# Second attention: probability products as float32r pairs for the chunks of 512 columns

**Profiler page.** The page is one execution under the profiler, slowest core; times in us unless marked ns, Lnnn a source line. Parts: engine busy times, 40 slices in busy tenths (PEclk is TensorE's granted clock), DMA queues, the critical chain, the costliest instruction groups (busy, mean ns, idle before and its releaser), DMA issues. The chain is left out here.

```text
span 2260.9 us, 32665 instructions
## 1 busy us (share of the span) xinstructions
PE 1931.5 (85%) x10598; PEld 1543.1 (68%) x10599; DVE 1276.3 (56%) x2884; ACT 711.2 (31%) x1302; POOL 427.3 (19%) x404
## 2 busy tenths in 40 slices
PE   5988718888888992997997998984999999999996
PEld 4877618888888992555555555543778788788785
DVE  2566526666666566577676677563355355355353
ACT  2332202222222321453552553544222122122121
POOL 0033342222222003412312302101011011011010
PEclk9989859999999996999998999996999999999998
DMA  4112232222222113212321311205200000000000
GB/s 149 57 68 81 69 114 94 74 75 74 74 77 77 40 43 120 76 44 62 88 60 37 95 32 41 73 7 173 74 19 10 10 19 10 9 19 10 10 10 11
DMA packets 75538, 129.13 MB, mean 57 GB/s; under 512 B 9265, under 2 KB 58673, under 8 KB 73777
## 3 DMA queue, kind: packets, MB, share of 16 engines
q1 hardware_dynamic: 51040, 70.76, 9.7%
q0 software_dynamic: 14336, 47.50, 7.1%
q10 hardware_dynamic: 10064, 9.70, 1.2%
HBM read 80.49 MB, written 34.60 MB: 51 GB/s over the span
## 5 line engine op out<-in xcount | busy, mean ns | idle before, releaser
L1591 PE MATMUL mO<-mprob,mv 128*128 128x512 f32 (+3 forms) x768 | 333.3, 523 | 4.5 <-ACT mprob L1718 4.3
L1718 ACT ACTIVATE mprob<-mST 128x512 f32<-128x512 f32 (+3 forms) x384 | 183.3, 490 | 302.7 <-PE mST L1576 214.2
L1248 ACT ACTIVATE eh<-epsH,ebias 128x256 f32<-128x256 f32 x288 | 136.8, 475 | 407.0 <-PE epsH L1212 352.7
L192 PE MATMUL fmm<-fha,fh 128*128 128x512 f32 x1024 | 244.6, 398 | 12.1 <-ACT fh L287 6.6
L1853 DVE TENSOR_REDUCE mnmax<-mS 128x1 f32<-128x128 f32 (+7 forms) x256 | 188.0, 756 | 108.2 <-PE mS L1554 107.7
L192 PE MATMUL fmm<-fhb,fh 128*128 128x512 f32 x1024 | 242.0, 396 | 1.7 <-ACT fh L287 1.7
L1573 PE MATMUL mST<-mq_rows,mk_rows 128*128 128x512 f32 (+3 forms) x384 | 239.9, 635 | 3.0 <-DMA mq_rows<-mnmT_lo 3.0
L192 PEld LDWEIGHTS fmm<-fha,fh 128*128 128x128 f32 x1024 | 192.2, 189 | 64.5 <-ACT fh L287 7.1
L192 PEld LDWEIGHTS fmm<-fhb,fh 128*128 128x128 f32 x1024 | 191.5, 188 | 48.3 <-ACT fh L287 2.2
L327 ACT ACTIVATE fg<-fmm,fscl 128x512 f32<-128x512 f32 x128 | 88.0, 688 | 385.2 <-PE fmm L192 385.2
L277 POOL TENSOR_TENSOR fha<-fg,fha 128x512 fp32r<-128x512 f32 x64 | 82.5, 1290 | 603.9 <-ACT fha L297 603.9
(11 more groups left out here) (277 smaller groups left out, 4092.9 us busy)
## 6 DMA issues: line engine op xcount, KB each, us to landing
first_expert<-expert_weights_dram POOLq DMA_DIRECT2D x8, 2048.0 KB, 8.0
mchecked<-ffn_weights_dram SPq DMA_DIRECT2D x32, 352.0 KB, 3.0
fstaged<-ffn_weights_dram SPq DMA_DIRECT2D x20, 512.0 KB, 3.9
ex<-slots_dram SPq DMA_DIRECT2D x37, 256.0 KB, 2.6
results_dram<-ey ACTq DMA_DIRECT2D x37, 256.0 KB, 2.1
mq_rows<-mq_hi POOLq DMA_DIRECT2D x64, 128.0 KB, 2.6
axs<-xT_dram SPq DMA_DIRECT2D x4, 1024.0 KB, 7.1
axin<-x_dram SPq DMA_DIRECT2D x4, 1024.0 KB, 6.2
```

Of the source, the lines that this page charges most:

```text
L192: last = nc.tensor.matmul(ps, w, rhs[q][:, k, :], start=(k == 0 and q == 0), stop=(k == K - 1 and q == parts - 1))
L1248: nc.scalar.activation(h[:, m % 4], psH[m % 4][:], ACT.Relu, bias=bias[:, b, m:m + 1]).then_inc(h_act, 1)
L1591: nc.tensor.matmul(O[half][:, off:], v1[:, t, :], prob[c % 3][:, off:], start=(t == 0), stop=True, skip_group_check=(t > 0)).then_inc(pv_p ...
L1718: nc.scalar.activation(prob[c % 3][:, off:], ST[c % 2][:, off:], ACT.Exp).then_inc(ex, 1)
```

**Timings so far.**

| what | value |
|---|---|
| median of 3 runs | 2261.87 us (2261.5 to 2265.83) |
| the profiled execution's own time | 2262.59 us |
| its span in the trace | 2260.9 us |
| PE (TensorE) busy | 1931.5 us, 85% |
| PEld (weight loads) busy | 1543.1 us, 68% |
| DVE (VectorE) busy | 1276.3 us, 56% |
| ACT (ScalarE) busy | 711.2 us, 31% |
| POOL (GpSimd) busy | 427.3 us, 19% |
| check instructions (one a head) | 32, from 924.0 to 1505.0 us |

**Reference program.**

```python
k = x @ Wk
v = x @ Wv
q = jnp.einsum('btc,qcd->bqtd', x, Wq)
wei = jnp.einsum('bqtd,bsd->bqts', q, k) * scale
wei = jnp.where(causal, wei, -jnp.inf)
wei = jax.nn.softmax(wei, axis=-1)
out = jnp.einsum('bqts,bsd->btqd', wei, v)
out = out.reshape(b, t, -1)
return out @ Wp + bp
```

**Modification.** The six chunks of 512 columns get two exponentials, one in float32 and one written as float32r (`prob_hi`). GpSimd subtracts them (`prob_lo`), and TensorE multiplies both parts with float32r values: 32 columns of the high part of v, 32 of the low part, and ones. The six smaller chunks keep one float32 product. `weigh` now runs three chunks behind `scores_T`, across heads too, and there are four buffers. ScalarE copies 96 rows in one instruction to a staging tile, from which DMAs of the sync queue move three parts to `att`, `att_lo` and `sums`; VectorE adds the first two before it normalises. The stacking DMAs move from GpSimd's queue to the sync queue, and the gathers are spread among the subtractions.

```diff
+    RING, LAG = 4, 3
+        v1r = sb("v1r", [P, NT, P], F32R)
-        prob = [sb(f"prob{n}", [P, BANK]) for n in range(3)]
+        prob = [sb(f"prob{n}", [P, BANK]) for n in range(RING)]
+        prob_hi, prob_lo = ([sb(f"{part}{n}", [P, BANK], F32R) for n in range(RING)] for part in ("prob_hi", "prob_lo"))
+        stage = [sb(f"stage{n}", [3 * HD, SEQ]) for n in range(2)]
...
+        WHOLE = (1, 2, 3, 9, 10, 11)
+        SPLIT = [c for c in range(NCH) if c not in WHOLE]
+        NS = len(SPLIT)
-        TILES_AT = {1: (0, 1), 2: (2, 3), 3: (4, 5), 4: (6,), 5: (7,)}
+        TILES_AT = {1: (0, 1), 2: (2,), 3: (3,), 4: (4, 5), 5: (6,), 6: (7,)}
+        GATHER_AT = {0: (0, 1), 1: (2,), 2: (3,), 3: (4, 5), 4: (6,), 5: (7,)}
...
+        def wait_scores_read(eng, b, h, c):
+            if c in WHOLE:
+                eng.wait_ge(ex, PRIMED + NCH * (HEADS * b + h) + c + 1)
+            else:
+                eng.wait_ge(hi_done, PRIMED + NS * (HEADS * b + h) + SPLIT.index(c) + 1)
...
+            def unstage(b, h, half):
+                wait_alone(sp, o_used, PRIMED + HALVES * (HEADS * b + h) + half + 1)
+                rows = slice(h % PER * HD, (h % PER + 1) * HD)
+                cols = slice(half * BANK, (half + 1) * BANK)
+                for r, dst in enumerate((att, att_lo, sums)):
+                    sp.dma_start(dst[rows, h // PER, cols], stage[h % 2][r * HD:(r + 1) * HD, cols]).then_inc(att_in[half][h % 2], 16)
...
+            def low(b, h, c):
+                n = HEADS * b + h
+                half, t = chunks[c]
+                off = max(0, t - PER * half) * P
+                pool.wait_ge(hi_done, PRIMED + NS * n + SPLIT.index(c) + 1)
+                nc.gpsimd.tensor_tensor(prob_lo[c % RING][:, off:], prob[c % RING][:, off:], prob_hi[c % RING][:, off:],
+                                        ALU.subtract).then_inc(lo_done, 1)
...
                 if h == 0 and c < 2:
                     pe.wait_ge(v_done, PRIMED + 2 * (b + 1))
+                elif c < 2:
+                    wait_scores_read(pe, b, h - 1, c - 2 + NCH)
                 else:
-                    pe.wait_ge(ex, PRIMED + NCH * n + c - 1)
+                    wait_scores_read(pe, b, h, c - 2)
...
-                pe.wait_ge(ex, PRIMED + NCH * n + c + 1)
                 off = max(0, t - PER * half) * P
-                nc.tensor.matmul(O[half][:, off:], v1[:, t, :], prob[c % 3][:, off:], start=(t == 0), stop=True,
-                                 skip_group_check=(t > 0)).then_inc(pv_ps, 1)
+                if c in WHOLE:
+                    pe.wait_ge(ex, PRIMED + NCH * n + c + 1)
+                    last = nc.tensor.matmul(O[half][:, off:], v1[:, t, :], prob[c % RING][:, off:], start=(t == 0), stop=True,
+                                            skip_group_check=(t > 0))
+                else:
+                    pe.wait_ge(hi_done, PRIMED + NS * n + SPLIT.index(c) + 1)
+                    nc.tensor.matmul(O[half][:, off:], v1r[:, t, :], prob_hi[c % RING][:, off:], start=(t == 0), stop=True,
+                                     skip_group_check=(t > 0))
+                    pe.wait_ge(lo_done, PRIMED + NS * n + SPLIT.index(c) + 1)
+                    last = nc.tensor.matmul(O[half][:, off:], v1r[:, t, :], prob_lo[c % RING][:, off:], start=False, stop=True,
+                                            skip_group_check=True)
+                last.then_inc(pv_ps, 1)
...
-                    scores_T(b, h, 0)
                     for c in range(NCH):
-                        if c + 1 < NCH:
-                            scores_T(b, h, c + 1)
+                        scores_T(b, h, c)
...
-                        weigh(b, h, c)
+                        if h or c >= LAG:
+                            weigh(b, *divmod(NCH * h + c - LAG, NCH))
+                for c in range(NCH - LAG, NCH):
+                    weigh(b, HEADS - 1, c)
...
-                nc.scalar.activation(att[rows, h // PER, cols], O[half][:HD, :], ACT.Copy)
-                nc.scalar.activation(sums[rows, h // PER, cols], O[half][HD:2 * HD, :], ACT.Copy).then_inc(o_used, 1)
+                act.wait_ge(att_in[half][h % 2], PRIMED + 48 * (HEADS // 2 * b + h // 2))
+                nc.scalar.activation(stage[h % 2][:, cols], O[half][:3 * HD, :], ACT.Copy).then_inc(o_used, 1)
...
-                        if h or c >= 3:
-                            act.wait_ge(pv_ps, PRIMED + NCH * n + c - 2)
-                        nc.scalar.activation(prob[c % 3][:, off:], ST[c % 2][:, off:], ACT.Exp).then_inc(ex, 1)
-                        if c == 1 and h:
+                        if h or c >= RING:
+                            act.wait_ge(pv_ps, PRIMED + NCH * n + c - RING + 1)
+                        nc.scalar.activation(prob[c % RING][:, off:], ST[c % 2][:, off:], ACT.Exp).then_inc(ex, 1)
+                        if c in SPLIT:
+                            nc.scalar.activation(prob_hi[c % RING][:, off:], ST[c % 2][:, off:], ACT.Exp).then_inc(hi_done, 1)
+                        if c == LAG and h:
                             copy_out(b, h - 1, 1)
-                        if c == PER + 2:
+                        if c == PER + LAG:
                             copy_out(b, h, 0)
...
-                    dve.wait_ge(o_used, PRIMED + HALVES * (HEADS * b + PER * group + PER - 1) + piece // 2 + 1)
+                    for n in range(2):
+                        dve.wait_ge(att_in[piece // 2][n], PRIMED + 48 * (HEADS // 2 * b + PER // 2 * (group + 1)))
+                nc.vector.tensor_tensor(att[:, group, cols], att[:, group, cols], att_lo[:, group, cols], ALU.add).then_inc(chain, 1)
...
-                    nc.vector.tensor_copy(v1[:, PER * c:PER * (c + 1), :HD],
-                                          ST[c][:].rearrange("p (t s) -> p t s", s=P)[:, :, 3 * HD:]).then_inc(v_done, 1)
+                    tiles, values = slice(PER * c, PER * (c + 1)), ST[c][:].rearrange("p (t s) -> p t s", s=P)[:, :, 3 * HD:]
+                    nc.vector.tensor_copy(v1r[:, tiles, :HD], values).then_inc(v_hi_done, 1)
+                    nc.vector.tensor_copy(v1[:, tiles, :HD], values)
+                    dve.wait_ge(v_hi_done, PRIMED + HALVES * b + c + 1)
+                    nc.vector.tensor_tensor(v1r[:, tiles, HD:2 * HD], values, v1r[:, tiles, :HD],
+                                            ALU.subtract).then_inc(v_done, 1)
```

More of the change, by code:

```diff
@@ L1340, in heads_phase @@
         sums = sb("sums", [P, KD, SEQ])
-        att = sb("att", [P, KD, SEQ])
+        att, att_lo = (sb(n, [P, KD, SEQ]) for n in ("att", "att_lo"))
         z = sb("z", [P, NT, D])
@@ L1362, in heads_phase @@
         names = ("const_in setup padded x1_in rows_ready x2_done res_done t_ps t_hi t_lo kv_ps kv_sb k_hi k_lo v_ps "
-                 "v_done q_ps q_hi q_lo s_ps mx nm_ps nm_hi nm_lo st_ps ex pv_ps o_used att_done pr_ps z_done chain x3_done "
+                 "v_hi_done v_done q_ps q_hi q_lo s_ps mx nm_ps nm_hi nm_lo st_ps ex hi_done lo_done pv_ps o_used att_done pr_ps z_done chain x3_done "
                  "x3_st st_done stA_done "
@@ L1366, in heads_phase @@
         (const_in, setup, padded, x1_ld, rows_ready, x2_done, res_done, t_ps, t_hi, t_lo, kv_ps, kv_sb, k_hi, k_lo, v_ps,
-         v_done, q_ps, q_hi, q_lo, s_ps, mx, nm_ps, nm_hi, nm_lo, st_ps, ex, pv_ps, o_used, att_done, pr_ps, z_done, chain,
+         v_hi_done, v_done, q_ps, q_hi, q_lo, s_ps, mx, nm_ps, nm_hi, nm_lo, st_ps, ex, hi_done, lo_done, pv_ps, o_used, att_done, pr_ps, z_done, chain,
          x3_done, x3_st, st_done, stA_done, check_hi, compared, miss_done, total_ps, flag_done) = (sem(n) for n in names)
@@ L1371, in heads_phase @@
         q_in = [sem(f"q_in{n}") for n in range(QB)]
+        att_in = [[sem(f"att_in{half}{n}") for n in range(2)] for half in range(HALVES)]
         check_in = [sem(f"check_in{n}") for n in range(2)]
@@ L1429, in store, with stack, max_in @@
                 sp.dma_start(tokens(x3_out, b), out_row[:]).then_inc(x3_st, 16)
+            def stack(b, h, earlier=True):
+                if h >= QB:
+                    wait_alone(sp, st_ps, PRIMED + NCH * (HEADS * b + h - QB + 1))
+                elif earlier:
+                    wait_alone(sp, st_ps, PRIMED + NCH * (HEADS * (b - 1) + QB * (HEADS_IN[h] - 1) + h + 1))
+                rows = slice(h % PER * HD, (h % PER + 1) * HD)
+                for r, part in enumerate((q4_hi, q4_hi, q4_lo)):
+                    sp.dma_start(q_rows[h % QB][r * HD:(r + 1) * HD, :].bitcast(F32),
+                                 part[rows, h // PER, :].bitcast(F32)).then_inc(q_in[h % QB], 16)
+            def max_in(b, h):
+                n = HEADS * b + h
+                for r, (row, ready) in enumerate(((nmT_hi, nm_hi), (nmT_lo, nm_lo))):
+                    wait_alone(sp, ready, PRIMED + n + 1)
+                    sp.dma_start(q_rows[h % QB][3 * HD + r:3 * HD + r + 1, :].rearrange("o (t q) -> o t q", q=P).bitcast(F32),
```

(75 more changed lines are left out.)

**After the run.** Slower: a run takes 6.4% more time than it did.

The changed kernel takes 2407.9 us (median of 4 runs, 2397.84 to 2415.81), against 2262.76 us (median of 4) for the kernel before, run beside it. The ratio is 1.0637, with a 95% interval of 1.0593 to 1.0681: slower by about 145 us. The profiled execution took 2397.84 us, its span is 2396.1 us.

What follows compares the result with a forecast made beforehand. The prediction took TensorE to set the pace in the second attention, with the lag and two score buffers giving back only part of its saving. It summed 2262 - 42 + 10 = 2230 us, between 2190 and 2275.

Steps and rivals of the forecast that it cites:

- The step that failed: Second attention, split chunks: GpSimd's subtraction of 1.29 us stays inside the lag of three chunks.
- The head of 13.9 us: Second attention: heads fall from 15.2 to about 13.9 us, 1.3 saved a head, 42 us in all.
- ScalarE's two exponentials of a chunk: Second attention, chunks 4 to 8: ScalarE needs 1.2 us for each, with the copy and the check about 7 us.
- The net gain: Whole kernel: 42 us saved in the heads, 10 us lost at sequence ends, 2262 to 2230 us.
- 10 us for all sequence ends: Four sequence ends: longer values step on VectorE and the DMA before normalisation, 2 to 3 us each by estimate.
- The rival: Split chunks: ScalarE and GpSimd wait in series, heads stay at 15.2 us or more, about 2280 us; slower 0.16.

**Why the prediction was wrong.**

The main cause of the measured outcome is GpSimd's subtraction of the two probability parts: with it cut from 512 to 64 columns and all else kept, the kernel took 2278.78 us instead of 2407.9, so 129 us of the 145 us lost hang on it.

The prediction was 2230 us, 2190 to 2275, with 0.75 for faster. Point by point:

- **The step that failed: GpSimd's subtraction of about 1.3 us stays inside the lag of three chunks by which the products follow the scores, and so costs nothing.** The length was right (1.31 us in the changed kernel), the conclusion was not, in two ways. First, in six heads of each sequence but the last GpSimd also issues two or four gathers, 0.97 us each, between the subtractions: the third and fourth come late, in heads with four gathers also the sixth, and TensorE stood 57.9 us in all before the low part. Second, VectorE was left out: its instructions that read two tensors in SBUF, and some short ones that read one, wait while GpSimd subtracts. The comparison of 704 columns rose from 0.88 to 1.42 us on average, a multiply-add of 256 columns from 0.47 to 1.66; they stand ahead of the next head's row maxima, for which TensorE waits (35.8 us, 26.4 before).
- **Each route alone is enough for most of the loss.** With nothing waiting for the subtraction, but GpSimd doing as much of it, the kernel took 2388.59 us, and TensorE's wait for the maxima grew to 105.9 us; with the wait kept and VectorE's comparison, multiply-adds and addition exchanged for one-operand instructions, 2369.11. With both, heads 2 to 4 of the second sequence (counted from 0) fell to 14.0 us beside the gathers, and the kernel to 2333.36: later heads stayed at 20 us, where a multiplication that was not exchanged took 5.02 us beside four subtractions (in the first sequence; its mean before was 0.42).
- **The clock multiplies both.** Where TensorE was busy 95.82 of 100 us its granted clock was 1.00; in the same stretch of the changed kernel it was 0.81. In one of its heads, after stops of 0.48 and 1.40 us, a mask product took 0.33 us instead of 0.23 (granted clock 0.50, 1.2 instead of 2.4 GHz) for some 3 us; with one-operand instructions on VectorE the same two stops were followed by some 9 us of this. With the same matmuls and the short subtraction, the profiled execution was 117.5 us shorter than the changed kernel's (2278.6 against 2396.1), and by these traces 65.1 us of that are TensorE's busy time (1900.2 against 1965.3) and 52.4 its idle time. The prediction had no term for the clock.
- **The head of 13.9 us was nearly right where little stands beside the subtraction.** In the last sequence of the changed kernel, which gathers nothing, heads 2 to 4 take 14.2 us each at a granted clock of 1.00; with the short subtraction, 14.0. From there on VectorE's instructions and the subtractions hold each other up even without gathers, and heads 5 and 6 take 18.4 and 15.4 us, against 14.0 with the short subtraction. In part the 13.9 is luck, as one term under it was over-sized: ScalarE's two exponentials of a chunk were put at 1.2 us, but in the run with the short subtraction the pairs start 0.96 us apart, since the next exponential starts before the last has ended.
- **The net gain was too high even so.** With the short subtraction the kernel is 0.5% slower than before, not 1.4% faster. With the float32 products kept everywhere and only the new order taken, heads are 14.4 us and the kernel 2271.83 us. So of the microsecond that a head became shorter, the split itself gives about a half (14.4 to 14.0) and the order the other (15.0 to 14.4), and both are given back elsewhere: from the first check to the last, the trace with the short subtraction is only 2.3 us shorter than the trace before, since above all the last head of each of the first three sequences is 4.0 to 5.8 us longer; it begins its first check 10.2 us later (934.2 against 924.0) and has 9.9 us more from the last check to the end of the span. The prediction had 10 us for all sequence ends, an estimate worked out from no row, and no run shows that term by itself. Of the late start, 4.0 us have come about before the second attention's first instruction on VectorE (858.0 against 854.0), in parts that the change leaves alone, and up to 2.1 us are that experiment's own, which clears four more buffers; the rest was not taken apart.
- **The rival was the wrong one.** That ScalarE and GpSimd wait for each other in series, chunk by chunk, gave 2280 us as the bad end; with ScalarE's second exponential cut to 64 columns the kernel still took 2393.83 us. The pairs that mattered were GpSimd and VectorE, and TensorE behind GpSimd.

The Trainium skill's page "SBUF — State Buffer", section "SBUF: two separate sides", says that VectorE and GpSimd share one pair of SBUF ports, held by one instruction at a time, and that a VectorE instruction with two SBUF inputs is blocked while a GpSimd instruction that reads SBUF has it. By that rule, the trace agrees as to who is held: in the changed kernel the comparison took 3.85 us beside three subtractions, and in the run that exchanged it a maximum over as many columns, with one input, took 0.89 us amid three. This page of the Trainium skill has the pair held for the whole of one instruction; here the comparison waited for two or three subtractions in a row in six heads and came between two of them in three, and the measurement decides.

What stays open is how the 129 us divide between the two routes, which cannot be read as a sum because either brings the clock down and the hold-ups grow when the direct wait is gone; why a held instruction waits for a whole train at one time and for one subtraction at another; and whether gathers placed after the last subtraction would have removed the direct wait, which was not tried.

**What to carry to other kernels.**

Before work is given to an idle GpSimd, list what VectorE does at the same time: a VectorE instruction that reads two tensors in SBUF may be held until a whole train of GpSimd instructions is over (5.02 us instead of 0.42 here), what stands behind it in VectorE's order is held too, and VectorE can hold GpSimd in turn (1.92 us instead of 1.28). Price a new wait of TensorE with the stretch at the lower clock that may follow it, not with its own length. And read the head (or tile) that runs without the side work: here heads 2 to 4 of the last sequence, at 14.2 us, told at once that the split worked and what it collided with.

**What the runs showed of the hardware.**

- A held VectorE instruction can wait for several GpSimd instructions in a row: 3.85 us beside three subtractions (3.72 us), 5.02 us beside four (4.96 us). It does not always: in three heads of the changed kernel's last sequence the comparison came between two subtractions and took 1.07 to 1.08 us.
- VectorE holds GpSimd in turn: a subtraction of 512 columns takes 1.28 us, but up to 1.97 when a VectorE instruction with two tensors in SBUF was there first; in the changed kernel 18 of 192 take over 1.45 us.
- A VectorE instruction of 128x8 that reads one tensor in SBUF was held too: 0.76 us on average in the changed kernel, 0.17 with the subtraction cut to 64 columns. The maximum over 1024 columns of PSUM kept its 1.22 us.
- ScalarE's exponentials of 512 columns last 0.60 to 0.63 us each but start 0.48 us apart, in the kernel with the short subtraction:

```profile
1150.86 0.60 ACT L1786 ACTIVATE mprob<-mST 128x512 f32<-128x512 f32 x1
...
1151.34 0.62 ACT L1788 ACTIVATE mprob_hi<-mST 128x512 fp32r<-128x512 f32 x1
...
1151.82 0.63 ACT L1786 ACTIVATE mprob<-mST 128x512 f32<-128x512 f32 x1
```

- A subtraction of 64 columns on GpSimd takes 0.32 us where one of 512 takes 1.28 (the middle values of 192 each).
